# Four-layer attention and expert kernel: one PSUM bank moves from the work items to the scores, and the rotary attention gets another list of turns

### What is the reference?

```python
# 16 query heads, 4 key-value heads of width 128
q = rms_norm(x @ Wq, q_norm_w)                 # (B, 256, 16, 128)
k = rms_norm(kv_in @ Wk, k_norm_w)             # (B, keys, 4, 128)
v = kv_in @ Wv
# layer 1: kv_in is context and tokens (1601 + 256 keys), and
#          q = _rope(q, draft_position_ids); k = _rope(k, full_position_ids)
# layer 3: kv_in is the context alone, no rope
scores = einsum('bhqd,bhkd->bhqk', q, k) * scale
probs = softmax(scores, axis=-1)
attn = einsum('bhqk,bhkd->bhqd', probs, v)
return attn.reshape(B, 256, 16 * 128) @ Wo
```

### What was edited?

The scores get three PSUM banks (0, 1, 4) instead of two, and wait for the readers of the tile three turns back. The items of both attentions get two banks (2, 3) instead of three. The list of turns of the rotary attention is written anew: the same tasks, in part in other turns, with the gathers (GP) and additions (GA) of group 0 one to a turn from turn 4 on, the angle steps (RA) one to a turn, and Y, KX2, W2 and KR6, KR7 elsewhere. The list of the attention without rotary positions stays as it is.

```diff
--- before.py
+++ after.py
@@ -715,11 +715,11 @@
 
 GROUP_TURNS = {
     True: (
-        "Y0< KR6< PR0 GP4 GP5", "MX1 KR7< GP6 GP7", "NB1 KX2< W0< PX0", "Q0 RA0 GA4 GA5 GP8 GP9", "Y1< RS0",
-        "Q1 GA6 GA7 GP10 GP11", "KX3<", "QN0 W2< RA1 RA2 GA8 GA9 GP12 GP13", "KV0 QN1", "KV1 QR0 GA10 GA11 GP14 GP15",
-        "KV2 QR1", "KV3 QR2 RA3 GA12 GA13", "OX0 KN0 QR3 GA14 GA15", "KV4 KR0", "KV5 KR1", "KV6 W1 RA4", "MX0", "NB0 QX0",
-        "KV7 RA5", "KX0 KN1", "KV8 KR2", "KV9 KR3", "KV10 RA6", "OX1 N0", "KV11", "KX1 KN2", "KV12 KR4 RA7",
-        "KV13 KR5 NZ0", "KV14 RA8", "QX1 KN3 NX0",
+        "QX1<", "MX1 KR6<", "NB1 KR7<", "Q0", "W0< PR0 GP4", "RS0 GP5", "Q1 GA4 GP6", "KX3< PX0 GA5 GP7 QN0",
+        "KV0 QN1 GA6 GP8", "OX0 KV1 QR0 RA0 GA7 GP9", "KV2 QR1 RA1 GA8 GP10", "KV3 QR2 RA2 GA9 GP11",
+        "KV4 KN0 QR3 W1 RA3 GA10 GP12", "KV5 RA4 GA11 GP13", "KV6 KR0 RA5 GA12 GP14", "KV7 KR1 RA6 GA13 GP15",
+        "MX0 KN1 GA14", "NB0 KV8 KR2 GA15", "QX0 KR3 RA7", "KV9 RA8", "KX0 KV10 N0", "KV11", "KX1 KN2 KV12",
+        "OX1 KR4 NZ0", "Y0 KR5", "KV13", "Y1", "KX2 KV14", "W2", "KN3 NX0",
     ),
     False: (
         "QX1<", "MX1", "NB1 KX2< KN3<", "Q0", "KX3< W0<", "", "Q1", "QN0", "OX0 KV0", "KV1 QN1", "KV2", "KV3 N0",
@@ -801,7 +801,7 @@
     TURNS = GROUPS * T
     SHIFT_LAG, EXP_LAG, VALUE_LAG = KT + 3, KT + 5, KT + 6
     RING = VALUE_LAG + 2
-    SCORE_BANKS, MAX_BANK = (0, 1), 5
+    SCORE_BANKS, MAX_BANK = (0, 1, 4), 5
     END_TURN, END_LOW = TURNS + VALUE_LAG - KT + 3, TURNS + SHIFT_LAG
     KB = [(t0, min(t0 + 4, KT)) for t0 in range(0, KT, 4)]
     KEND = [t[0] for t in tiles] + [NK]
@@ -905,7 +905,7 @@
                 b = g // KVH + 1 if attend else 0
                 return m.x[:, b * QT:(b + 1) * QT, :]
 
-            ITEM_BANKS = (2, 3, 4) if attend else (2, 3, 6, 7)
+            ITEM_BANKS = (2, 3) if attend else (2, 3, 6, 7)
             ZEROED = 4 + (1 if rope else 0)
             NORMS = 3 if rope else 2
 
@@ -1170,16 +1170,16 @@
                         u, t = divmod(n, KT)
                         g, G = divmod(u, NG)
                         at, r, _own = tiles[t]
-                        if n >= 2:
-                            if (n - 2) % KT:
-                                pe.wait_ge(peaked, peaks(n - 2))
+                        if n >= 3:
+                            if (n - 3) % KT:
+                                pe.wait_ge(peaked, peaks(n - 3))
                             else:
-                                pe.wait_ge(kept, n - 1)
+                                pe.wait_ge(kept, n - 2)
                         if g and G == 0 and t % 4 == 0:
                             pe.wait_ge(item_free, number[("KX", g - 1, t // 4)] + 1)
                         if g and t == 0:
                             pe.wait_ge(item_free, number[("QX", g - 1, G)] + 1)
-                        out = m.ps[0:r, SCORE_BANKS[n % 2], :]
+                        out = m.ps[0:r, SCORE_BANKS[n % 3], :]
                         cols = slice(G * 512, (G + 1) * 512)
                         pe.matmul(out, kt[0][:, at:at + r], qt[0][:, cols], start=True, stop=False)
                         pe.matmul(out, kt[0][:, at:at + r], qt[1][:, cols], start=False, stop=False)
@@ -1314,7 +1314,7 @@
                         act.wait_ge(st_ready, n + 1)
                         if n >= RING:
                             act.wait_ge(pv_done, n - RING + 1)
-                        act.activation(slot(n)[0:r, :], m.ps[0:r, SCORE_BANKS[n % 2], :], ACT.Copy,
+                        act.activation(slot(n)[0:r, :], m.ps[0:r, SCORE_BANKS[n % 3], :], ACT.Copy,
                                        scale=k_rstd[0:r, g % 2, t:t + 1]).then_inc(kept, 1)
 
                     def NB(g, i):
@@ -1548,7 +1548,7 @@
                             dve.wait_ge(peaked, peaks(n - 1))
                         elif u:
                             dve.wait_ge(item_ready, number[("MX", u // NG, 1 - u % NG)] + 1)
-                        dve.scalar_tensor_tensor(out=peak[0:r, :], in0=m.ps[0:r, SCORE_BANKS[n % 2], :],
+                        dve.scalar_tensor_tensor(out=peak[0:r, :], in0=m.ps[0:r, SCORE_BANKS[n % 3], :],
                                                  scalar=k_rstd[0:r, u // NG % 2, t:t + 1],
                                                  in1=(slot(n - 1) if t == 1 else peak)[0:r, :],
                                                  op0=ALU.mult, op1=ALU.max).then_inc(peaked, 1)
```

### What does the profiler show before the change?

The page is one execution under the profiler, slowest core; times in us unless marked ns, Lnnn a source line. Parts: engine busy times, 40 slices in busy tenths (PEclk is TensorE's granted clock), DMA queues, the critical chain, the costliest instruction groups (busy, mean ns, idle before and its releaser), DMA issues. The chain is left out here.

```text
span 3567.8 us, 64144 instructions
## 1 busy us (share of the span) xinstructions
PE 3307.5 (93%) x23332; PEld 2865.7 (80%) x23332; DVE 2278.6 (64%) x4533; ACT 2248.8 (63%) x5204; POOL 1560.8 (44%) x1584
## 2 busy tenths in 40 slices
PE   6858958999999999998899999897999999999989
PEld 5658956889989989997666665586999999999888
DVE  8976746776676676666777777435655555555544
ACT  3316746777777777775476676415777777777743
POOL 0012146776676667673120220103555555555534
PEclk8879978999999999999999999899999999999999
DMA  5206522211120120001100000113221121110011
GB/s 191 93 28 230 215 95 69 86 63 37 42 79 31 37 91 31 31 19 60 76 1 38 34 5 1 77 38 116 72 84 60 42 73 42 60 68 31 31 39 39
DMA packets 74457, 227.83 MB, mean 64 GB/s; under 512 B 7780, under 2 KB 29472, under 8 KB 69152
## 3 DMA queue, kind: packets, MB, share of 16 engines
q1 hardware_dynamic: 68288, 184.34, 14.6%
q0 software_dynamic: 3696, 37.68, 2.8%
q10 hardware_dynamic: 2160, 1.71, 0.2%
HBM read 178.60 MB, written 45.11 MB: 63 GB/s over the span
## 5 line engine op out<-in xcount | busy, mean ns | idle before, releaser
L1196 PE MATMUL ps<-a_v_rows,a_ring 128*128 128x129 f32 (+1 forms) x7168 | 937.6, 276 | 10.5 <-DVE a_o_rows L1577 9.8
L1551 DVE SCALAR_TENSOR_TENSOR a_peak<-ps,a_k_rstd,a_peak 128x512 f32<-128x512 f32 (+1 forms) x768 | 575.8, 750 | 565.7 <-ACT a_ring L1317 554.9
L1317 ACT ACTIVATE a_ring<-ps,a_k_rstd 128x512 f32<-128x512 f32 (+1 forms) x896 | 615.9, 688 | 488.7 <-PE ps L1186 448.8
L1196 PEld LDWEIGHTS ps<-a_v_rows,a_ring 128*128 128x128 f32 (+1 forms) x7168 | 877.3, 192 | 30.5 <-issue 13.9
L1438 POOL TENSOR_TENSOR a_ring<-a_ring,a_negb 128x512 f32<-128x512 f32 (+1 forms) x506 | 645.5, 1298 | 260.0 <-ACT a_negb L1326 252.4
L1332 ACT ACTIVATE a_ring<-a_ring 128x512 f32<-128x512 f32 (+1 forms) x896 | 563.2, 631 | 13.2 <-DVE a_ring L1568 12.3
L1184 PE MATMUL ps<-a_qt,a_kt 128*128 128x512 f32 (+1 forms) x896 | 426.2, 476 | 23.7 <-DVE a_peak L1551 18.4
L1084 PEld LDWEIGHTS ps<-a_wr,a_ct 128*128 128x128 f32 (+1 forms) x2496 | 352.9, 189 | 51.0 <-issue 14.4
L1084 PE MATMUL ps<-a_wr,a_ct 128*128 128x256 f32 (+1 forms) x2496 | 373.5, 287 | 16.1 <-DMA a_ct<-ctx_lo 15.9
L1186 PE MATMUL ps<-a_qt,a_kt 128*128 128x512 f32 (+1 forms) x896 | 356.2, 398 | 0.0
L1185 PE MATMUL ps<-a_qt,a_kt 128*128 128x512 f32 (+1 forms) x896 | 355.0, 396 | 0.0
(11 more groups left out here) (465 smaller groups left out, 6023.2 us busy)
## 6 DMA issues: line engine op xcount, KB each, us to landing
a_wr<-a_w SPq DMA_DIRECT2D x96, 512.0 KB, 4.5
a_w<-a_wr SPq DMA_DIRECT2D x32, 512.0 KB, 3.9
a_wr<-a_w SPq DMA_DIRECT2D x48, 256.0 KB, 3.6
a_ct<-ctx_hi SPq DMA_DIRECT2D x8, 1090.0 KB, 5.7
a_ct<-ctx_lo SPq DMA_DIRECT2D x8, 1090.0 KB, 8.4
f_we<-in_f_experts SPq DMA_DIRECT2D x8, 1088.0 KB, 9.2
ctx_hi<-a_ct SPq DMA_DIRECT2D x4, 1602.0 KB, 5.4
ctx_lo<-a_ct SPq DMA_DIRECT2D x4, 1602.0 KB, 9.3
```

The costliest lines, as they stand in the source:

```text
L1196: ins = pe.matmul(m.ps[:, 6 + i // 2, (i % 2) * 256:(i % 2) * 256 + VW], slot(n)[0:r, i * P:(i + 1) * P], v_rows[u // NG % 2][0:r, t, :], ...
L1317: act.activation(slot(n)[0:r, :], m.ps[0:r, SCORE_BANKS[n % 2], :], ACT.Copy, scale=k_rstd[0:r, g % 2, t:t + 1]).then_inc(kept, 1)
L1551: dve.scalar_tensor_tensor(out=peak[0:r, :], in0=m.ps[0:r, SCORE_BANKS[n % 2], :], scalar=k_rstd[0:r, u // NG % 2, t:t + 1], in1=(slot(n - ...
```

### How long did it take before?

| | |
|---|---|
| median of 3 runs | 3567.54 us (3563.59 to 3569.49) |
| profiled execution | 3569.49 us, span 3567.8 us, mean granted clock 0.957 |
| TensorE (PE) busy | 3307.5 us, 93% of the span |
| VectorE (DVE) busy | 2278.6 us, 64% |
| ScalarE (ACT) busy | 2248.8 us, 63% |
| GpSimd (POOL) busy | 1560.8 us, 44% |
| scores matmuls L1184, L1185, L1186 | 896 each, mean 476, 396, 398 ns |
| values matmuls L1196 | 7168, mean 276 ns |
| first and last scores, L1184 | 544.1 us and 3414.0 us, the two attentions with other layers between them |

### What was predicted before the run?

TensorE was taken to set the time, so only waits could go: gains 7 + 3 + 4 + 3 = 17 us, less 4 us for two item banks, 3567.5 - 17 + 4 = 3554.5 us; predicted 3554 us, from 3538 to 3575.

### Did it help?

Change in run time: +1.2%.

The changed kernel takes 3605.56 us (3605.40 to 3612.86, 3 runs) against 3567.54 us before; the ratio is 1.0115, 95% interval 1.0092 to 1.0139. It is slower by 38 us, where 13 us faster was forecast.

What follows compares the result with a forecast made beforehand.

Steps and rivals of the forecast that it cites:

- Two item banks instead of three cost 4 us: Both attentions: where a turn holds two items, TensorE can wait for an item bank; charged 4 us.
- 7 of the 10 us at the start go, and 3 us of clock: Rotary attention's first 156 us: some 7 of 10.0 us of score waits go, about 3 us more from clock.
- The term for the clock: Start of the rotary attention: about 3 us gained from a clock that falls for less time.
- About 4 of 4.6 us in the middle go: Rest of the rotary attention: with angle steps spread out, about 4 of the remaining 4.6 us of score waits go.
- 3 us in the other attention go: Attention without rotary turns: of 3.8 us of score waits for the running maximum, perhaps 3 go.
- The strongest way to the other side: Two-item turns, about four in each of 32 groups, each wait 0.3 us: 38 us cost, 3588 us; slower 0.18.

### Why was the prediction wrong?

**The main cause.** The new list of turns puts work too close behind the work that it depends on, or behind the last user of its bank, for TensorE, which had next to no slack (busy 889.4 of 900 us in the middle of the rotary attention before). A turn is one tile's scores and the items that the list names for it. Two places in each group of 30 turns make most of the 38 us. The output product Y0 runs one turn behind the turning OX1 that feeds it and waits for its low half, which VectorE makes, so that the turn takes 4.08 us instead of 3.00; with Y0 alone put one turn later the kernel took 3588.3 us instead of 3605.6, 17.3 us less (16.5 us by the traces). And the run KX0, KV10, KV11, KX1, KV12 of keys, five items in three turns of which one holds no value product, goes through two item banks; with KX1 alone moved out of it the kernel took 3594.1 us, 11.4 us less (9.7 us by the traces). Both moves, with the steps of the rotary angles (RA) placed anew as well, took it to 3579.0 us. The loss isn't spread evenly: a plain group grew by 1.8 us, and each of the three groups that hold angle steps by 5.2 to 6.3 us, together 12.4 us more than three plain ones. They took 77.2, 76.0 and 74.9 us with the new list and the old banks too (77.2, 76.6 and 76.6 with both, 72.0, 70.3 and 70.3 before), so most of this comes from the list as well; which of its places does it was only found in part. With all three moves these three groups together are 6.1 us over the kernel before instead of 17.8.

**"Two item banks instead of three cost 4 us."** Right as a mechanism, wrong in size and in where it was looked for. The prediction set one item's service, about 1 us, against a turn of about 2.1 us; the mean turn of a plain group was 2.3 us before, and the mean isn't what decides. The new list has turns of 1.5 us beside turns with two items, and an item waits for the reader of the item but one before it, through ScalarE's copy and exponential and VectorE's queue. With the new list and the old banks the kernel took 3593.1 us, 12.4 us less than with the changed banks; with the old list the changed banks, the third for the scores and the one less for the items together, cost nothing (3567.0 us, ratio 1.0003). So the move of a bank has no price of its own; it depends on the order of the items.

**The list was charged nothing.** The prediction's sum counted what the list might relieve (gathers, angle steps) and put what its new neighbours cost at nothing; it never looked for a producer right ahead of its consumer. That is the step that failed worst: with the new list and the old banks the kernel took 3593.1 us, 25.6 us more than before, where the prediction had the list gain. Y0 behind OX1 costs 1.08 us in 15 groups, 16 us, and three item banks don't help it (12.3 us of waits in 15 places with the list alone). The Trainium skill, page "Perfetto Trace Analysis", section "Optimization Strategy", says that a gap which repeats on the saturated engine can mean too few buffers for the next tile. By that rule, the trace agrees for the key items (the turn with KX1 and KV12 took 4.12 us with two banks and 3.55 us with three) and not for the output product, whose turn took 4.08 us with either.

**"7 of the 10 us at the start go, and 3 us of clock."** This was for the waits of the scores for the running maximum, with the gathers one to a turn. Wrong. The first group grew from 64.2 to 67.1 us, and the list did it: it took 66.9 us with the new list and the old banks, 64.0 us with the new banks and the old list. One gather a turn puts the later gathers behind GpSimd's rotations, and VectorE, which adds them, waited 6.0 + 4.1 us for them where it had waited 2.3 + 1.0 us. The 1.0 us before, then both waits after:

```profile
DVE x_slots L1498 <- DMA a_z<-y_slots,slot: 1.0, 1, 1.0
```

```profile
DVE x_slots L1498 <- DMA a_o_rows<-y_slots,slot: 6.0, 3, 4.2
...
DVE x_slots L1498 <- DMA a_z<-y_slots,slot: 4.1, 3, 1.9
```

TensorE met that through the item banks instead of the score banks, and its mean granted clock from 570 to 590 us was 0.56 instead of 0.74. The term for the clock was misplaced too: with the list alone the clock in this stretch was 0.91, and the group took 66.9 us all the same, as TensorE waited 14.5 us for the running maximum in its first 66 us. While it waits for VectorE, a higher clock gave next to nothing back. That the rotations cause the later landings is read from the order of the list and was not isolated.

**"About 4 of 4.6 us in the middle go."** This was for the same waits in the later groups, with the angle steps spread out. The waits for the maximum went, and their cost did not. With the three score banks and the old list they fell from 14.6 to 5.0 us over the rotary attention, while the waits for outputs rose from 6.6 to 10.7 us and 9.7 us of waits for items came up; the time was the same. The third score bank let TensorE run ahead of a late VectorE only as far as the next thing that VectorE owed it, which in part was one of the two item banks. How much it would give with three item banks no run shows. The angle steps were not relieved either: moved apart in the changed kernel they gave 3608.4 us, no gain.

**"3 us in the other attention go."** Right: 3.4 us. With its list unchanged it went from 964.3 to 960.9 us. The five other kernels with the new banks took 960.3 to 960.9 us, and the one with the new rotary list and the old banks 963.6 us.

**The strongest way to the other side** was that turns with two items wait for an item bank, for 3588 us. The direction and a part of the cause were there, but as 0.3 us in 128 turns of both attentions. In truth the attention without rotary positions paid nothing net, the rotary one 15.8 us net of what the third score bank gave, and the rest was the list. It was given 0.18, too little for a change that takes a bank from the items and writes the order anew around an engine that was 98.8% busy there.

**What stays open.** With the three moves the kernel is still 11.5 us above the one before. By groups of 30 turns the first took 67.0 us against 64.2, the three with angle steps 73.0, 72.9 and 72.8 against 72.0, 70.3 and 70.3, and a plain one 69.9 against 69.5: 2.8 us, 6.1 us for the three together, and 0.4 us each. The traces say where a part of it stands. In a plain group two turns are still 0.27 and 0.28 us longer than with three item banks (the one with KV2 and the one with KV11), and in the groups with angle steps the transposed positions PX0 still wait for an item bank, 3.2 us in three places. No run takes these out, and the rest of the 6.1 us isn't isolated.

### What carries over to other kernels?

In a software pipeline of in-order engines, check a new order by its neighbours: for each item, how long from the item that feeds it, and from the item that last had its bank, through every engine's queue, in the shortest turns and not in the mean one. A bank is worth what the order makes of it: the same move of one bank was free with one list and cost 12.4 us with another. And a wait that names a late engine need not be worth anything when it goes: see first whether that engine owes something else right behind.

### What did the runs show of the hardware?

In the first group of the changed kernel TensorE waited 2.0 us until 565.7 us and 1.5 us until 569.0 us. A 128x512 scores product took 0.39 us behind the first wait, 0.46 us at 567.0 us, ahead of the second, and 0.63 us behind that one. The mean granted clock was 1.00 from 565 to 567 us, 0.55 from 567 to 569 us and 0.50 from 571 to 585 us, which is the lower level, 1.2 GHz: it fell while that product at 567.0 us ran, between the two waits. TensorE waited another 1.5, 2.6 and 1.1 us at the lower level, the last until 582.5 us, and then ran without a wait of note until 590.0 us; the product was back at 0.40 us at 587.7 us, and the clock was 0.83 from 587 to 589 us and 1.00 from 589 to 592 us.

The Trainium skill, page "PSUM — Partial Sum Buffer", section "Specifications (TRN2)", gives eight banks in a partition; the kernel after uses all of them (three for scores, two for items, one for the spread maximum, two for values), as the kernel before did.
